# Attention in double steps with four shift matmuls together, and weight casts issued in quarters

### What is the reference?

```python
scores = jnp.einsum('bqhd,bkhd->bhqk', q, k_exp) * hd ** (-0.5)
attn = jax.nn.softmax(scores, axis=-1)
out = jnp.einsum('bhqk,bkhd->bqhd', attn, v_exp).reshape(b, s, d)
x = x + out @ wo + bo
...
h = jax.nn.silu(routed_x @ w1[e].T) * (routed_x @ w3[e].T)   # for each expert e
out_r = out_r + h @ w2[e].T * m
```

### What does the change do?

The loop over 8 steps of a unit becomes a loop over 4 double steps. In each, the two key matmuls of step a come first, then the shift matmuls of a and of b, on four different sets of 32 rows, then the key matmuls of b (for b the shift matmul now starts the accumulation). Then four times: one score row and four value matmuls. VectorE writes the shift for four sets of rows. The transposes move ahead of the rows. Each cast still to be issued in attention is split in four DMAs of 32 rows, spread over the units.

```diff
@@ gpsimd_program
     for w in range(UNITS):
-        if k < len(caches) and 3 * (k - first) <= w:
+        while k < len(caches) and 3 * (4 * (k - first) + piece) <= 4 * w:
             dst, src = caches[k]
-            gp.dma_start(dst, src).then_inc(S.cache_ld, 16)
-            k += 1
+            gp.dma_start(dst[piece * 32:(piece + 1) * 32, :], src[piece * 32:(piece + 1) * 32, :]
+                         ).then_inc(S.cache_ld, 16)
+            k, piece = (k + 1, 0) if piece == 3 else (k, piece + 1)
@@ shift_cols
-        own.mark(ve.tensor_copy(cols[:, :, 0:2, 0], nm))
+        own.mark(ve.tensor_copy(cols[:, :, :, 0], nm))
@@ tensor_program
-    for u in range(UNITS + 2):
+    for u in range(UNITS):
+        g = u // 4 // (H // G)
+        for k in range(4):
+            a, b = 2 * k, 2 * k + 1
...
+            if k == 0:
+                te.wait_ge(S.a_sh, u + 1)
+            ge(te, S.a_e, 8 * u + a - 1)
+            key_scores(te, R, u, g, a, start=True, stop=False)
+            add_shift(te, R, u, a, start=False, stop=True).then_inc(S.p_s, 1)
...
+            ge(te, S.a_e, 8 * u + b - 1)
+            add_shift(te, R, u, b, start=True, stop=False)
+            key_scores(te, R, u, g, b, start=False, stop=True).then_inc(S.p_s, 1)
+            if k == 2 and u + 1 < UNITS:
+                turn_shift(te, R, S, u + 1)
+            if k == 3 and u >= 2:
+                turn_normed(te, R, S, u)
...
+            for i in range(4):
+                if u + 2 < UNITS:
+                    score_rows(te, R, S, 16 * (u + 2) + 4 * k + i)
+                if u > 0:
+                    values(te, R, S, u - 1, k, i)
...
+def key_scores(te, R, u, g, st, start, stop):
+
+    for i in range(2):
+        kc = 2 * st + i
+        mm = te.matmul(R.pp[st % 2][:, i * 512:(i + 1) * 512], R.kt[g][:, kc * 128:(kc + 1) * 128],
+                       R.q[:, u * 512:(u + 1) * 512], start=start, stop=stop)
+    return mm
+
+
+def add_shift(te, R, u, st, start, stop):
+
+    for i in range(2):
+        r = 32 * (2 * (st % 2) + i)
+        mm = te.matmul(R.pp[st % 2][:, i * 512:(i + 1) * 512], R.onesb[r:r + 32, :],
+                       R.sh[u % 2][r:r + 32, :], start=start, stop=stop)
+    return mm
...
-def values(te, R, S, u, st):
+def values(te, R, S, u, qt, part):
...
-    if half == 0:
+    if part == 0:
         ge(te, S.a_raw, a)
-        te.wait_ge(S.a_e, 8 * u + 8)
-    for kc in range(8 * half, 8 * half + 8):
+    if part % 2 == 0:
+        te.wait_ge(S.a_e, 8 * u + (4 if qt == 0 and part == 0 else 8))
+    for kc in range(4 * part, 4 * part + 4):
```

More of the change, by code:

```diff
@@ L449, in gpsimd_program @@
     k = first = 1 + len(QCACHE)
+    piece = 0
     gp.wait_ge(S.p_out, 24 + 4 * H)
@@ L482, in gpsimd_program @@
     gp.wait_ge(S.v_pos, 1)
-    gp.wait_ge(S.cache_ld, 16 * 24)
+    gp.wait_ge(S.cache_ld, 16 * (first - 3 + 4 * (len(caches) - first)))
     gp.wait_ge(S.v_widx, 1)
@@ L726, in shift_cols @@
     cols = R.mt[u % 2][:].rearrange("p (j r w) -> p j r w", j=4, r=4)
-    nm = R.nm[:].unsqueeze(2).broadcast_to([128, 4, 2])
+    nm = R.nm[:].unsqueeze(2).broadcast_to([128, 4, 4])
     if part == 0:
@@ L735, in shift_cols @@
         ge(ve, S.p_mt, u - 1)
-        own.mark(ve.tensor_copy(cols[:, :, 0:2, 0], nm))
+        own.mark(ve.tensor_copy(cols[:, :, :, 0], nm))
     else:
         own.wait()
-        ve.tensor_tensor(cols[:, :, 0:2, 1], nm, cols[:, :, 0:2, 0], ALU.subtract).then_inc(S.v_mt, 1)
+        ve.tensor_tensor(cols[:, :, :, 1], nm, cols[:, :, :, 0], ALU.subtract).then_inc(S.v_mt, 1)
 def rope(ve, own, R, S, m):
@@ L1132, in tensor_program @@
     turn_shift(te, R, S, 0)
-    for u in range(UNITS + 2):
+    for u in range(UNITS):
+        g = u // 4 // (H // G)
+        for k in range(4):
+            a, b = 2 * k, 2 * k + 1
+            if u == 0 and k == 0:
+                te.wait_ge(S.a_ev, NKQ - 2)
+            if k == 0:
[3 more added lines that the diff above has]
+            add_shift(te, R, u, a, start=False, stop=True).then_inc(S.p_s, 1)
+            if u == 0 and k == 0:
+                te.wait_ge(S.a_ev, NKQ)
+            ge(te, S.a_e, 8 * u + b - 1)
[5 more added lines that the diff above has]
+                turn_normed(te, R, S, u)
+            if k == 0 and u + 2 < UNITS:
+                te.wait_ge(S.v_out, 8 + 4 * ((u + 2) // 4 + 1))
+            for i in range(4):
[3 more added lines that the diff above has]
+                    values(te, R, S, u - 1, k, i)
+    for u in range(UNITS, UNITS + 2):
         if u == UNITS:
@@ L1136, in tensor_program @@
             te.wait_ge(S.wo_ld, 16)
[L1137 to L1167, removed]
-                for i in range(4):
-                    mm = te.transpose(R.pb[7][:, :].bitcast(BF16)[:, 512 + i * 128:640 + i * 128],
-                                      R.aon[u % 2][:, i * 128:(i + 1) * 128], R.idb[:])
-                mm.then_inc(S.p_ao, 1)
+        for k in range(4):
+            if u == UNITS:
+                for i in range(4):
+                    values(te, R, S, u - 1, k, i)
+            if u == UNITS and k < 3 or u == UNITS + 1 and k == 0:
+                out_proj(te, R, S, 0, k if u == UNITS else 3)
+            if k == 3:
+                turn_normed(te, R, S, u)
     te.wait_ge(S.rc_ld, 32)
@@ L1292, in turn_shift, with turn_normed @@
     mm.then_inc(S.p_mt, 1)
-def values(te, R, S, u, st):
-    qt, half = divmod(st, 2)
+def key_scores(te, R, u, g, st, start, stop):
[10 more added lines that the diff above has]
+    return mm
+def turn_normed(te, R, S, u):
+    te.wait_ge(S.q_nm, u - 1)
+    te.wait_ge(S.a_sh, min(u + 2, UNITS))
+    for i in range(4):
+        mm = te.transpose(R.pb[7][:, :].bitcast(BF16)[:, 512 + i * 128:640 + i * 128],
+                          R.aon[u % 2][:, i * 128:(i + 1) * 128], R.idb[:])
+    mm.then_inc(S.p_ao, 1)
+def values(te, R, S, u, qt, part):
     a = 4 * u + qt
     g = u // 4 // (H // G)
-    if half == 0:
+    if part == 0:
         ge(te, S.a_raw, a)
-        te.wait_ge(S.a_e, 8 * u + 8)
-    for kc in range(8 * half, 8 * half + 8):
+    if part % 2 == 0:
+        te.wait_ge(S.a_e, 8 * u + (4 if qt == 0 and part == 0 else 8))
+    for kc in range(4 * part, 4 * part + 4):
         mm = te.matmul(R.pb[6][:, 0:VW],
@@ L1306, in values @@
                        R.vtm[:, g, kc, :], start=(kc == 0), stop=(kc == 15))
-    if half == 1:
+    if part == 3:
         mm.then_inc(S.p_av, 1)
```

### Where does the old version spend its time?

The page is one execution under the profiler, slowest core; times in us unless marked ns, Lnnn a source line. Parts: engine busy times, 40 slices in busy tenths (PEclk is TensorE's granted clock), DMA queues, the critical chain, the costliest instruction groups (busy, mean ns, idle before and its releaser), DMA issues.

```text
span 2887.1 us, 52280 instructions; the slowest of 8 cores (2868.5 to 2887.1 us)
## 1 busy us (share of the span) xinstructions
PE 2776.9 (96%) x19122; PEld 1526.4 (53%) x19122; DVE 1356.3 (47%) x2325; ACT 1038.3 (36%) x1550; POOL 337.2 (12%) x294
## 2 busy tenths in 40 slices
PE   4999999999999999999998998999999899999999
PEld 3644455555555555544444445555464555646776
DVE  4655877677777777754444611212121121212555
ACT  3555566666666666661112011111111111111000
POOL 3200000000000000012231100001000010101211
PEclk8999999999999999999999999999999999999999
DMA  9999999986546546443568959677795978758996
GB/s 265 153 117 120 119 148 110 111 100 111 91 86 118 110 96 118 80 97 140 189 201 268 322 196 323 244 290 249 253 314 225 314 253 286 261 222 293 329 316 241
DMA packets 77524, 569.01 MB, mean 197 GB/s; under 512 B 32592, under 2 KB 32864, under 8 KB 45152
## 3 DMA queue, kind: packets, MB, share of 16 engines
q0 software_dynamic: 31920, 420.81, 62.0%
q1 hardware_dynamic: 45360, 144.85, 14.0%
HBM read 600.37 MB, written 210.76 MB: 281 GB/s over the span
## 4 chain that ended last, share of the span: by engine, by line
PE 88%; DMA 5%; DVE 2%; issue 2%; ACT 1%; POOL 0%; DVEq 0%; ACTq 0%; POOLq 0%; SPq 0%
PE pp L1347 18%; PE pb L1280 10%; PE pp L1251 9%; PE pb L1347 9%; PE pb L1304 8%; PE pp L1328 8%; PE pp L1147 8%; PE pp L1268 6%; PE pp L1151 6%; PE pb L1251 4%; DMA w1b<-s_w,widx 3%; DMA xin<-x 2%; PE pp L1116 1%; DMA w1b<-s_w 1%; PE pp L1358 1%
## 5 line engine op out<-in xcount | busy, mean ns | idle before, releaser
L720 DVE TENSOR_REDUCE mx<-pb 128x1 f32<-128x512 f32 x1024 | 659.4, 686 | 259.2 <-PE pb L1280 258.5
L985 ACT ACTIVATE et<-pp 128x1024 bf16<-128x1024 f32 x512 | 524.0, 1023 | 313.7 <-PE pp L1151 302.3
L1304 PE MATMUL pb<-kv,et 128*128 128x129 bf16 x4096 | 326.9, 222 | 9.7 <-ACT raw L981 4.7
L1304 PEld LDWEIGHTS pb<-kv,et 128*128 128x128 bf16 x4096 | 274.1, 98 | 97.2 <-issue 23.0
L1280 PE MATMUL pb<-kv,q 128*128 128x512 bf16 x1024 | 314.2, 387 | 3.2 <-DVE mx L720 2.8
L1147 PE MATMUL pp<-q,kv 128*128 128x512 bf16 x1024 | 307.5, 382 | 6.6 <-issue 4.2
L1251 PE MATMUL pp<-w2b,h 128*128 128x512 bf16 x1312 | 294.6, 382 | 3.5 <-DMA w2b<-s_w,widx 2.0
L1347 PE MATMUL pp<-xtb,w3b 128*128 128x256 bf16 (+2 forms) x1920 | 282.6, 308 | 2.7 <-issue 2.7
L1347 PE MATMUL pp<-xtb,w1b 128*128 128x512 bf16 (+2 forms) x1760 | 270.8, 315 | 12.1 <-DMA w1b<-s_w,widx 10.8
L1328 PE MATMUL pp<-xnt,wsl 128*128 128x512 bf16 x1152 | 253.0, 380 | 0.7 <-DMA wsl<-wkp 0.7
L1347 PEld LDWEIGHTS pp<-xtb,w3b 128*128 128x128 bf16 x1920 | 178.2, 98 | 101.1 <-issue 2.8
(11 more groups left out here) (226 smaller groups left out, 2419.9 us busy)
## 6 DMA issues: line engine op xcount, KB each, us to landing
s_out<-base SPq DMA_DIRECT2D x43, 1024.0 KB, 10.3
s_w<-w1p POOLq DMA_DIRECT2D x9, 4096.0 KB, 32.2
s_w<-w3p POOLq DMA_DIRECT2D x9, 4096.0 KB, 31.3
s_w<-w2p POOLq DMA_DIRECT2D x9, 4096.0 KB, 29.3
xin<-x SPq DMA_DIRECT2D x16, 1024.0 KB, 27.9
xres<-x SPq DMA_DIRECT2D x16, 1024.0 KB, 7.9
s_xmid<-xres SPq DMA_DIRECT2D x16, 1024.0 KB, 3.8
y<-base SPq DMA_DIRECT2D x16, 1024.0 KB, 10.8
```

Of the source, the lines that this page charges most:

```text
L720: ve.tensor_reduce(R.mx[n // 16 % 2][:, n % 16:n % 16 + 1], R.pb[4 + n % 2][:, 0:512], AX.X, ALU.max).then_inc(S.v_max, 1)
L985: sc.activation(R.et[u % 2][:, st * 1024:(st + 1) * 1024], R.pp[st % 2][:, :], AF.Exp, scale=1.0 / HD).then_inc(S.a_e, 1)
L1304: mm = te.matmul(R.pb[6][:, 0:VW], R.et[u % 2][:, kc * 512 + qt * 128:kc * 512 + (qt + 1) * 128], R.vtm[:, g, kc, :], start=(kc == 0), sto ...
```

### What were the times without the change?

| | |
|---|---|
| time, median of 3 runs | 2894.48 us |
| the profiled execution's own time | 2888.11 us |
| its span, slowest core (2) | 2887.1 us |
| TensorE matmul busy | 2776.9 us, 96% |
| VectorE busy | 1356.3 us, 47% |
| ScalarE busy | 1038.3 us, 36% |
| GpSimd busy | 337.2 us, 12% |
| software-issued DMA queue, share of 16 engines | 62.0% |

### What was expected?

TensorE was taken as the bound, with score rows newly waiting for VectorE's reductions: double steps of 3.64 to 3.74 us against 3.54, +25 to +50 us, less about 3, casts 0; expected 2918 us, 2875 to 2962 in 8 cases of 10.

### Faster or slower?

Change in run time: +0.84%.

| | before | after |
|---|---|---|
| time, median | 2894.23 us | 2919.72 us |
| undisturbed executions | 2892.7 to 2894.5 us | 2914.6 to 2922.0 us |
| ratio after/before | | 1.0084, 95% interval 1.0061 to 1.0107 |
| TensorE matmul busy | 2776.9 us | 2732.9 us |
| VectorE, ScalarE busy | 1356.3, 1038.3 us | 1350.7, 1025.9 us |

The change costs about 25 us, 0.8%. Some executions of a program on 8 cores run with a lowered clock on one die and are much longer: the medians here of the kernel before, the changed kernel and the one with halved row maxima count one such among four and are 0.3, 2.2 and 5.0 us higher for it, the ratios leave them out, and where a single time stands in place of a median it is of an undisturbed execution.

The account below looks back on a forecast made before the run.

Parts of the forecast that it names:

- The saving: TensorE, shift matmuls: four at once spare 0.3 to 0.4 us a double step, some 90 us if nothing waited.
- The new wait: Score rows, two PSUM banks: the fourth row starts 1.89 us after the first, where it would have come at 1.35.
- The sum: Attention: a double step of 3.64 to 3.74 us against 3.54, +25 to +50 us over 248, less about 3.
- The signal: Between a reduction on VectorE and the score row waiting for it: about 0.1 us, an estimate.
- The allowance for two more weight loads: In the group of four shift matmuls: 0.32 to 0.42 us, the range allowing for two more weight loads.
- room for two exponentials of 1.02 us: ScalarE in a double step: two exponentials of 1.02 us each fit into it.
- The casts: DMA issues for expert weights: same bytes in four times as many issues, counted as 0.
- The feared case: Shift matmuls don't overlap, waiting for second bank: double step 0.3 us longer, about 2970 us; slower by over 2%: 0.17.

### Why was the prediction right?

The kernel became 25 us slower (2894.2 to 2919.7 us, ratio 1.0084, interval 1.0061 to 1.0107), because the four score rows of a double step now come in one burst into two PSUM banks, and the third and fourth wait until VectorE has reduced the row two before them. That wait eats more than the four shift matmuls at once save. With nothing left out, and only the two key matmuls of the second step (with the transpositions behind them) moved between the second and the third row, the kernel took 2823.3 us. The mechanism was forecast rightly, the sizes nearly; that the time came within 2 us of the forecast is in part luck, as the sum below shows.

- **The saving.** The forecast was that four 32-row shift matmuls take 0.32 to 0.42 us together, like two, which spares 0.3 to 0.4 us. They took 0.33. With them two and two in the new order the double step grew from 3.66 to 4.08 us and the kernel to 3023.2 us: the saving is 0.42 us and 104 us in all, real and fully on TensorE's path. It is a little more than forecast, because the key matmuls ahead of a shift group take 0.53 us to its start, and only 0.44 us where rows follow them. The Trainium skill ("TensorE: Matmul & The Clock Gate", Part 3 on packing small matmuls) says that matmuls on different groups of 32 rows run at the same time, 3.07 times as fast for four with 512 columns. The trace agrees that they overlap, all four starting within 0.01 us; no run here measures that factor.
- **The new wait.** The forecast was that the fourth row can't start before 0.50 us until the first reduction begins, 1.29 for two reductions and 0.1 for the signal, 1.89 us after the first row, where TensorE alone would come at 1.35. It started at 1.92. The wait shows before the third row: TensorE's waits for the maxima went from 2.8 us in 5 waits to 69.3 us in 254. In starts the rows lost 1.92 - 1.35 = 0.57 us in each of 248 double steps, 141 us.
- **The proof that it is this wait.** With each maximum taken over half the elements a reduction took 0.42 us, the fourth row came at 1.51, and the kernel took 2831.0 us, 89 less; the same cut in the old order gave only 10 to 13 us, and left the median unit of four double steps at its 14.55 us. VectorE needed no relief, though: it was idle for 293.5 us, nearly all of it waiting for rows. With full reductions and the keys moved into the gap the fourth row came at 1.93 us as before, the double step fell to 3.24 us, and the kernel gained 96 us. Rows in a burst, not the work of VectorE, are the cause.
- **The sum.** Forecast were 3.64 to 3.74 us for a double step against 3.54, or +25 to +50 us, less 3 for the two units without rows. That makes some 2916 to 2941 us, and the 2918 that was named stands at its low end without a reason given. Measured, the double step is 3.66 us, and the median time of a unit of four double steps went from 14.55 to 15.11 us, about +34 us over 61 units. Three things that the forecast did not have then bring it back near the number. Units longer than the median one, with idle times of TensorE of up to some us each that the profile mostly puts to no engine, took 15.8 us before and 6.3 after beyond the median unit: -9.5 us (units 2 to 59, medians of the cores). The last two units gave back about 6 us and not 3, since before TensorE also waited there for a copy of ScalarE. And the slowest core, which the metric takes, grew by 25 us where the median core grew by 17. What causes the longer units stays open; they grow where TensorE is less often held at the rows (35.6 us with the keys in the gap, 1.3 with the shift matmuls two and two).
- **The signal.** The estimate was 0.1 us; both held rows start 0.15 us after the reduction that they wait for. The allowance for two more weight loads in the shift group was not needed.
- **ScalarE.** It was held to have room for two exponentials of 1.02 us in a double step; it has, with 140.7 us idle before them, and TensorE's longest waits name no exponential.
- **The casts.** They were counted as 0. Alone in the old order the quarters gave a ratio of 0.9981 (0.9962 to 0.9999), so zero to some 10 us of gain, and left the median unit at 14.55 us; with the casts whole in the new order it stayed at 15.11 us, and the kernel took 2909.2 us at best, still slower than before. They don't make the loss.
- **The feared case**, shift matmuls that don't overlap because a semaphore wait stands between the pairs, about 2970 us, did not come: in the step shown the exponentials that free both banks end at 1003.52 us (1001.58 + 1.94), and the shift matmuls start at 1004.70, 1.2 us later, which is also the median of core 7, so that wait does not hold. The 2970 was also too low by the forecast's own terms: 0.64 us for the two pairs makes the double step 3.96 us, 0.42 and not 0.3 above 3.54, and the time about 2995 us. With the pairs really apart the kernel took 3023.2.

### What carries over to other kernels?

When work is merged into larger steps, look at what else lands in a burst: a producer with two buffers may send two results at its own pace and the third only at the consumer's, however idle the consumer is on average. For the fourth result, compute its distance from the first as (time to the first consumption + two consumptions + signal) against the producer's own three distances, and put other work between the second and third result. In this kernel that turned a loss of 25 us into a gain of 71.

### What did the runs show of the hardware that was not expected?

- Halving the elements of a reduction from PSUM cut its mean duration from 686 to 424 ns, not to half. Distances between starts say more than durations, because a reduction starts before the record of the one ahead has ended. Two of 512 elements back to back start 0.608 us apart (the median; 1002.29 and 1002.89 above). Two of 256 elements start 0.341 us apart (median, in the old order, where the pair below takes 0.76 us with a second record of 0.41 to 0.42). That is 1.04 ns an element and some 75 ns beside. The Trainium skill ("Vector Engine (DVE) Microarchitecture Reference", section 5.2) gives 1.04 ns per column and about 75 ns per instruction; the trace agrees with both.

```profile
1011.07 0.76 DVE L720 TENSOR_REDUCE mx<-pb 128x1 f32<-128x256 f32 x2 [1.23 <-PE pb L1280]
```

- A wait shows in the profile as less than it costs: 0.26 us idle before the third row, while its start moved by 0.42 us, from 0.45 to 0.87 after the second. Distances between starts told the cost.
